# The last sequence's attention output moves into the first expert steps, and GpSimd's indirect writes follow a table

## The diff under test

The jobs `y0` to `lg` of the last sequence leave the attention block. In the expert block the normalisation stands ahead of the steps, in two banks in turn, and the rest stands between shared steps 0 to 7; routing the second half's tokens then follows in steps 6 to 16, and the sorted rows' writes start at step 17. GpSimd's order comes from a table that a function counts out at build time: up to 1.4 indirect writes a step, 0.8 of them sorted rows once the routed steps run, less where it has a power for the norm to do. The results' buffer has 28 slots in place of 24. The low parts of the 16 expert weight pieces go from VectorE to GpSimd. The second half's final normalisation (32 tiles) goes from VectorE to GpSimd too, and the mixing of that half runs four tiles in three steps from step 176, in place of a tile a step from 173. The identity and the shared weights stay in SBUF over both blocks.

```diff
+    def chained(self):
+        return 0 <= self.number - 1 < B - 1
...
-    return 0 <= number + STAGE[job] < B
+    return 0 <= number + STAGE[job] < (B - 1 if STAGE[job] == -1 else B)
...
-        yraw = [sb(f"yraw{n}", [P, NQUAD, T]) for n in range(2)]
+        yraw = [sb("yraw0", [P, NQUAD, T]), keep["yraw_last"]]
...
-MIX = ((PARTED + CSLOT + 20, 8, 5), (PARTED + NSLOT + 5, 1, 1))
+MIX = ((PARTED + CSLOT + 24, 3, 2), (PARTED + NSLOT + 8, 3, 4))
 SPLIT_AT = 8
 PAUSE = 256
-YTURN = 24
+YTURN = 28
+WRITES_FROM = 17
+LAST = {"yn": 0, "o": 2, "ln": 4, "lg": 6, "prefix": 10}
+WRITES_A_STEP, NORM_TAKES, TOKENS_A_STEP = 1.4, 0.4, 0.8
...
+def writes_by_step():
+    room, tokens, results, plan = 0.0, 0, 0, {}
+    for step in range(WRITES_FROM, len(KINDS) - DOWN):
+        made = min(max(step + DOWN - PARTED + 1, 0), NSLOT)
+        room = min(room + WRITES_A_STEP, 2.5) - NORM_TAKES * sum(mixed_at(turn, 2) is not None for turn in turns_at(step))
+        due = 2 * CT if step < PARTED else int(tokens_first + TOKENS_A_STEP * (step - PARTED + 1))
+        now = [tokens, results]
+        while room >= 1 and tokens < min(due, 2 * CT):
+            tokens, room = tokens + 1, room - 1
+        while room >= 1 and results < made:
+            results, room = results + 1, room - 1
+        if step == PARTED - 1:
+            tokens_first = tokens
+        plan[step] = (range(now[0], tokens), range(now[1], results))
+        assert made - results < YTURN - 1
+    assert (tokens, results) == (2 * CT, NSLOT)
+    return plan
...
+                def last_norm(i):
+                    view = x_ps[i % 2][:].rearrange("p (h c) -> p h c", c=VW)
+                    dve.wait_ge(S["last_ps"], i + 1)
+                    if i:
+                        dve.wait_ge(S["last_normed"], 2 * i)
+                    dve.reciprocal(last_sum[:].unsqueeze(2), view[:, :, HD:HD + 1]).then_inc(S["last_normed"], 1)
+                    dve.wait_ge(S["last_normed"], 2 * i + 1)
+                    dve.tensor_tensor(last_y[:, i], view[:, :, 0:HD], last_sum[:].unsqueeze(2).to_broadcast([P, NH, HD]),
+                                      ALU.mult).then_inc(S["last_normed"], 1)
+                def last_chain(step):
+                    if step == LAST["o"]:
+                        dve.wait_ge(S["last_ps"], QT + 2)
+                        dve.wait_ge(S["last_rows_done"], 1)
+                        dve.tensor_tensor(last_x[:].rearrange("p i c -> p (i c)"), x_ps[1][:],
+                                          last_in[:].rearrange("p i c -> p (i c)"), ALU.add).then_inc(S["last_x_done"], 1)
+                        dve.wait_ge(S["last_x_done"], 1)
+                        for i in range(QT):
+                            dve.bn_stats(last_stats[:, i, :], last_x[:, i, :]).then_inc(S["last_x_done"], 1)
+                        dve.wait_ge(S["last_x_done"], 1 + QT)
+                        for i in range(QT):
+                            dve.bn_aggr(last_mean[:, i, :], last_stats[:, i, :]).then_inc(S["last_x_done"], 1)
+                    elif step == LAST["ln"]:
+                        dve.wait_ge(S["last_rows_done"], 3)
+                        for i in range(QT):
+                            dve.tensor_scalar(last_x[:, i, :], last_x[:, i, :], last_mean[:, i, 0:1], last_rstd[:, i:i + 1],
+                                              ALU.subtract, ALU.mult).then_inc(S["last_x_done"], 1)
+                    elif step == LAST["lg"]:
+                        dve.wait_ge(S["last_ps"], QT + 4)
+                        dve.tensor_copy(logits[:, last, :], x_ps[1][:, 0:QT * NE].rearrange("p (i e) -> p i e", e=NE)) \
...
+                for i in range(QT):
+                    last_norm(i)
+                    if i == 1:
+                        for w in range(2):
+                            keep_rest(NE, w)
                 route = routing(dve, S, keep, 1, prefix)
...
+                    last_chain(step)
...
-                    if split_at(step):
-                        keep_rest(*split_at(step))
-                    if step == 1:
+                    if LAST["lg"] <= step < LAST["prefix"]:
+                        for _ in range(3):
+                            if next(route) == "top":
+                                dve.wait_ge(S["routed"], 7)
+                                dve.tensor_tensor(ratio[:], top[1][:], top[0][:], ALU.subtract).then_inc(S["exponents"], 1)
+                    elif step == LAST["prefix"] + 1:
                         dve.wait_ge(S["prefix_ps"], 2)
-                        dve.tensor_copy(prefix[:], h_ps[:]).then_inc(S["prefix_kept"], 1)
+                        dve.tensor_copy(prefix[:], x_ps[0][:]).then_inc(S["prefix_kept"], 1)
                         dve.wait_ge(S["prefix_kept"], 1)
-                    elif step < 0:
-                        next(route, None)
-                    elif 2 <= step < 10:
-                        next(route, None)
-                        next(route, None)
-                    elif 10 <= step < PARTED:
-                        next(choosing if step < 15 else weighing, None)
+                        next(route)
+                    elif LAST["prefix"] + 1 < step < WRITES_FROM:
+                        for _ in range(3):
+                            next(route, None)
+                    elif WRITES_FROM <= step < WRITES_FROM + 5:
+                        next(choosing, None)
+                    elif step == PARTED + 4:
+                        dve.tensor_tensor(expo[:], logits[:], top[0][:].unsqueeze(2).to_broadcast(by_expert),
+                                          ALU.subtract).then_inc(S["exponents"], 1)
+                    elif PARTED + 10 <= step < PARTED + 20:
+                        next(weighing, None)
...
+                    for turn in turns_at(step):
+                        normed = mixed_at(turn, NORM_LAG - 1)
+                        if normed is not None and normed < CT:
...
+                        if group == B - 1:
+                            sp.wait_ge(S["last_xT_stored"], 16)
                         sp.dma_start(group_in[group % 2][:], dram["x1T"][group]).then_inc(group_loaded[group % 2], 16)
+                    if step == STEPS[0]:
+                        sp.dma_start(last_in[:], io["x"][B - 1].rearrange("(i p) c -> p i c", p=P)).then_inc(S["last_loaded"], 16)
+                    if step == LAST["lg"] - 1:
+                        sp.wait_ge(S["last_kept"], 2)
+                        sp.dma_start(dram["x1T"][B - 1], last_T[:]).then_inc(S["last_xT_stored"], 16)
...
+                                    sp.wait_ge(y_stored[slot], 16 * -(-((chunk + 1) * CSLOT - slot) // YTURN))
...
+                def last_job(bank, srcs, signal):
+                    for i, src in enumerate(srcs):
+                        done = pe.transpose(bank[:, i * P:(i + 1) * P], src, ident[:])
+                    done.then_inc(S[signal], 1)
+                def last_chain(step):
+                    if step == LAST["yn"]:
+                        pe.wait_ge(S["last_normed"], 2 * QT)
+                        last_job(x_ps[0], [last_y[:, i].rearrange("p h d -> p (h d)") for i in range(QT)], "last_ps")
+                    elif step == LAST["o"] - 1:
+                        pe.wait_ge(S["last_kept"], 1)
+                        for i in range(QT):
+                            done = pe.matmul(x_ps[1][:, i * P:(i + 1) * P], last_T[:, i * P:(i + 1) * P], keep["wo"][:],
+                                             start=True, stop=True)
+                        done.then_inc(S["last_ps"], 1)
+                    elif step == LAST["ln"]:
+                        pe.wait_ge(S["last_x_done"], 1 + 3 * QT)
+                        last_job(x_ps[0], [last_x[:, i, :] for i in range(QT)], "last_ps")
+                    elif step == LAST["lg"] - 1:
+                        pe.wait_ge(S["last_kept"], 2)
+                        for i in range(QT):
+                            done = pe.matmul(x_ps[1][:, i * NE:(i + 1) * NE], last_T[:, i * P:(i + 1) * P], keep["gw"][:],
+                                             start=True, stop=True)
+                        done.then_inc(S["last_ps"], 1)
+                    elif step == LAST["prefix"]:
+                        pe.wait_ge(S["chosen"], 1)
...
+                for i in range(QT):
+                    if i >= 2:
+                        pe.wait_ge(S["last_normed"], 2 * (i - 1))
+                    last_job(x_ps[i % 2], [yraw[:, g, i * P:(i + 1) * P] for g in range(NQUAD)], "last_ps")
...
-                            pe.wait_ge(S["weight_rest"], 2 * (NE + 1))
+                            pe.wait_ge(S["weight_rest"], 2 * NE)
...
+                def keep_rest(e, w):
+                    pool.wait_ge(S["weight_kept"], 2 * (e + 1) + w + 1)
+                    pool.tensor_tensor(w_in[:, e, w, 1, :], raw[:, e, w, :], w_in[:, e, w, 0, :].bitcast(F32),
+                                       ALU.subtract).then_inc(S["weight_rest"], 1)
```

(121 more changed lines are left out.)

151 lines of the change are left out of this document (71 added, 80 removed).

## What the kernel has to compute

```python
# x: 16 sequences of 512 tokens, 128 channels
def attention(x):                       # 16 heads of 8
    q = x @ q_w + q_b ; k, v = split(x @ kv_w + kv_b)
    att = softmax(causal(q @ k.T / sqrt(8) + alibi))
    return (att @ v) @ o_w + o_b
x = layernorm(x + attention(x))
logits = x @ gate_w.T                   # 8 experts, the best 2, their weights made to sum to 1
shared = silu(x @ sg.T) * (x @ su.T) @ sd.T          # hidden width 352
routed = sum of 2 experts: w_e * (silu(x @ eg.T) * (x @ eu.T) @ ed.T)
out = layernorm(x + shared + routed)
```

## Baseline

| | |
|---|---|
| time, median of 3 runs | 1271.03 us (1270.96 to 1278.48) |
| the profiled execution's time; its span | 1268.95 us; 1267.2 us |
| mean granted TensorE clock | 0.948 |
| busy: PE, DVE, ACT, POOL | 1061.2, 846.5, 701.9, 714.5 us |
| PE busy from 740 to 760 us, from 760 to 780 us | 12.79 us, 6.56 us |
| the first barrier's end; first shared step; first routed step | 772.5 us; 777.45 us; 837.66 us |
| the last shared product; the span's end | about 1241 us; 1267.2 us |

### Profiler output for the unedited kernel

The page is one execution under the profiler, slowest core; times in us unless marked ns, Lnnn a source line. Parts: engine busy times, 40 slices in busy tenths (PEclk is TensorE's granted clock), DMA queues, the critical chain, the costliest instruction groups (busy, mean ns, idle before and its releaser), DMA issues. The chain is left out here.

```text
span 1267.2 us, 28982 instructions
## 1 busy us (share of the span) xinstructions
PE 1061.2 (84%) x9396; PEld 718.0 (57%) x9396; DVE 846.5 (67%) x2198; ACT 701.9 (55%) x1513; POOL 714.5 (56%) x1310
## 2 busy tenths in 40 slices
PE   1577898899899988989899875998777999999991
PEld 0243444444444434444444334887667999999881
DVE  2567888888889899788978315752222333777597
ACT  1016666666666665566666643444444677777530
POOL 0004454554445453577767751678888666788642
PEclk9958999999999998899999986999999999999996
DMA  5634434353344423544442215212222222344333
GB/s 91 76 43 70 75 68 77 70 89 63 77 82 70 92 57 47 92 84 92 87 99 60 59 32 202 62 55 66 60 65 60 65 53 75 113 123 121 101 110 91
DMA packets 124771, 100.50 MB, mean 79 GB/s; under 512 B 19952, under 2 KB 115574, under 8 KB 124178
## 3 DMA queue, kind: packets, MB, share of 16 engines
q1 hardware_dynamic: 114786, 76.55, 30.3%
q0 software_dynamic: 8704, 16.87, 4.2%
q10 hardware_dynamic: 1136, 5.23, 1.2%
HBM read 37.88 MB, written 35.79 MB: 58 GB/s over the span
## 5 line engine op out<-in xcount | busy, mean ns | idle before, releaser
L709 ACT ACTIVATE probs<-scores 128x512 f32<-128x512 f32 x640 | 346.3, 599 | 108.1 <-PE scores L622 105.0
L772 POOL TENSOR_SCALAR_AFFINE_SELECT probs<-probs 128x256 f32<-128x256 f32 (+1 forms) x640 | 235.6, 381 | 252.2 <-ACT probs L709 242.0
L599 PE MATMUL maxed<-kstack,qstack 52*128 52x128 bf16 (+3 forms) x1152 | 225.2, 300 | 71.6 <-DMA kstack<-parts 38.3
L622 PE MATMUL scores<-qstack,kstack 64*128 64x128 bf16 (+3 forms) x1024 | 237.5, 304 | 42.3 <-ACT probs L709 16.8
L1147 DVE TENSOR_TENSOR e_hid<-e_gate,e_up_ps 128x352 f32<-128x352 f32 (+2 forms) x192 | 107.3, 559 | 202.4 <-ACT e_gate L1378 121.9
L919 DVE TENSOR_REDUCE maxA<-maxed 128x4 f32<-128x512 f32 x256 | 165.4, 682 | 83.3 <-PE maxed L606 81.9
L638 PE MATMUL pv<-probs,vaug 128*32 128x512 f32 (+3 forms) x2048 | 197.0, 458 | 2.9 <-POOL probs L772 2.9
L1448 POOL DMA_INDIRECT y_tokens<-e_raw,e_row_i x144 | 144.6, 1004 | 77.6 <-ACT e_raw L1400 45.1
L919 DVE TENSOR_REDUCE maxB<-maxed 128x4 f32<-128x512 f32 x256 | 162.2, 679 | 5.0 <-PE maxed L606 4.9
L604 PE MATMUL maxed<-causal,halves 64*128 64x256 bf16 (+1 forms) x640 | 160.1, 261 | 0.0
L622 PEld LDWEIGHTS scores<-qstack,kstack 64*128 64x128 bf16 x1024 | 75.9, 94 | 147.5 <-ACT probs L709 82.9
(11 more groups left out here) (161 smaller groups left out, 1870.7 us busy)
## 6 DMA issues: line engine op xcount, KB each, us to landing
qstack<-parts SPq DMA_DIRECT2D x192, 64.0 KB
kstack<-parts SPq DMA_DIRECT2D x192, 64.0 KB
x_sorted<-zeros SPq DMA_DIRECT2D x16, 580.5 KB
e_xs<-x_sorted SPq DMA_DIRECT2D x144, 64.5 KB
e_raw<-y_tokens SPq DMA_DIRECT2D x64, 128.0 KB
xin<-in_x SPq DMA_DIRECT2D x16, 256.0 KB, 3.1
xres<-in_x SPq DMA_DIRECT2D x16, 256.0 KB
x1T_all<-ynT SPq DMA_DIRECT2D x16, 256.0 KB
```

Of the source, the lines that this page charges most:

```text
L599: pe.matmul(bank[:, at:at + (k1 - k0) * P], q[rows, slot, i * P:(i + 1) * P], ks[rows, slot, k0 * P:k1 * P], start=first, stop=False, skip ...
L622: last = pe.matmul(scores[st.at(0, SEQ_UNITS, n) % SB][:, col:col + width], ks[rows, slot, kt * P:(kt + 1) * P], q[rows, slot, kt * P:T], ...
L709: act.activation(probs[g % 2][:, u * T:(u + 1) * T], scores[st.at(0, SEQ_UNITS, UNITS * g + u) % SB][:], ACT.Exp).then_inc(S["exp_done"], 1)
L772: pool.affine_select(out=view, in_=view, compare_op=ALU.is_ge, fill=0.0, base=0, pattern=pattern, channel_multiplier=-1).then_inc(S["maske ...
```

## Timing with the edit

Slower: a run takes 1.3% more time than it did.

The changed kernel takes 1288.02 us (median of 10, 1284.37 to 1293.51) beside 1272.26 us before (10 runs). The ratio is 1.0126, with a 95% interval of 1.01 to 1.0152. 1220 us had been forecast.

A forecast was written before the change was run, and what follows sets the result against it. Between the blocks a chain of single jobs was taken to bound, in the slow routed steps GpSimd's writes at 2.94 us a step. The terms, 19 - 6 + 33 + 5 = 51 us, gave 1220 us, range 1205 to 1240.

The forecast's parts named there:

- The earlier start of the shared steps: Between the blocks: with the jobs moved, the first shared step comes at about 758.5 us, 19 us earlier.
- Its own terms: At the barrier: it ends about 2.6 us behind 750.7 us, and the first shared step follows 4.8 us later.
- A longer shared stage: Shared steps: some 5 us of transposes and products move in, and GpSimd gets 16 weight subtractions; charged 6 us.
- The step that failed: Routed steps: at 1.4 writes a step GpSimd needs 2.06 us, just under PE; 33 us kept as gain.
- The waste: Slow routed steps before the change: 43 sorted rows still left, times 0.84 us, 36 us lost.
- A wait of 3 us for the last sorted rows: Near step 92, where sorted rows end and the second half's loads start: 3 us charged.
- The tail: Behind the last product: two or three fewer tiles remain and VectorE loses one operation a tile; 5 us gained.
- The rival named: Routed steps: GpSimd stays the bound near 2.9 us a step, ScalarE waits; about 1272 us, within 1% given 0.03.

## Afterwards

### Why the prediction was wrong

The main cause of the loss: in the routed steps GpSimd issues its indirect DMA writes back to back, most of them 1.46 to 1.49 us after the one before, and while it does so the steps of all engines stretch from 2.08 us to 3.57 us (3.08 us in the kernel before). There are 12 more such writes to get out than before, and they come thicker: 2.27 a step and not 2. With the last sequence's work in the second block its tokens are routed later, so only 9 of the second half's 64 sorted rows, not 21, are written in the shared steps. In the kernel before, with nothing changed but that start (step 18 in place of step 10), the shared steps were 0.6 us shorter, the routed ones from step 64 to 96 15 us longer, and the time rose from 1272.07 to 1286.16 us, about as much as the whole change costs. In the changed kernel, with only the memset ahead of each write doubled, the same stretch of steps fell from 3.57 to 2.13 us each, and the whole to 1270.56 us in one run; with GpSimd held to its table by a wait on TensorE's step it was 1265.53 us, 22.5 us less.

- The earlier start of the shared steps was forecast at 19 us. It is 18 us, from 26.7 us between the last attention output and the first shared product to 8.7 us. This step was right. (Its own terms, 2.6 and 4.8 us behind 750.7 us, add up to 758.1 us and not to 758.5, which changes nothing.)
- A longer shared stage was charged with 6 us, most of it for the transposes and products that move in. It grew by 5.5 us, so the size was right, but in part by luck: up to the last shared step the stage grew by only 0.7 us, and the rest goes with a wait of 5.1 us at the first routed step for the last weight part from GpSimd. With these parts back on VectorE the stage is 3.7 us shorter.
- The step that failed: 33 us were to come from the routed steps, because a table of 1.4 writes a step would need 2.06 us of GpSimd's time, just under TensorE's step. The slow stretch got 18 us longer. It was wrong in two places. First, the table was taken for a rate. It is only an order; without a wait the engine took 2.27 writes a step and wrote each result as soon as it was made. Second, the price was taken to be GpSimd's time (two writes at 1.47 us make a step of 2.94 us, which happened to fit the 2.92 us read from 900 to 1000 us; that window ends in fast steps, and the slow ones took 3.08 us). With memsets of the same length in place of the row writes a step took 2.13 us with GpSimd busy for 64 of 78 us. What costs is indirect writes with too little room between them: later in that kernel, in a train of 35 result writes 1.46 us apart, four steps took 7.5 us each. The waste itself was put too low with 36 us: steps 28 to 80 of the kernel before took 154.8 us, where 52 steps of 2.08 us would take 108.2.

  The Trainium skill, in Perfetto Trace Analysis, section DMA Instruction — SWDGE (GPSIMD), says that the profiled end of such an instruction is when its descriptors are made, not when the data has moved. The trace agrees: a write shown for 0.97 us from 908.40 us let the next instruction, which waits for its landing, start only at 910.80 us, 2.4 us after its start, as the timeline of GpSimd in the changed kernel has it:

```profile
908.40 0.97 POOL L340 DMA_INDIRECT x_sorted<-x_all,place_best  x1 [0.17 <-issue]
910.80 0.24 POOL L1578 COPY x_all<-ids 128x32 f32<-128x32 f32 x1 [1.44 <-DMA x_sorted<-x_all,place_best]
```

- A wait of 3 us for the last sorted rows was charged. In the changed kernel it did not come, since GpSimd ran ahead (the last row was issued in step 68). With the longer memset it did, TensorE standing 7.6 us before the first late load; steps 88 to 96 grew by 21.6 us in all, with 15.4 us of waits of ScalarE for places in the results' buffer ahead of it.
- The tail was to give 5 us and cost 10. Two fewer tiles do remain behind TensorE's last product, 13 in place of 15, as forecast. But a wait on the way was missed: GpSimd's list puts the powers for the last norm between results, so the engine idled 23.45 us before the first power and wrote the last result late; the sync queue, in order, held the next groups' loads behind its wait, and four shared steps took 16.1 us in place of 9.4. With results written as they are made, once the rows are placed, these steps took 10.2 us and the ratio fell from 1.0126 to 1.0072. At the very end a tile costs GpSimd 1.54 us (0.84 us for the normalisation, 0.56 us for the power and small gaps), where the chain of VectorE and GpSimd took 1.22 us a tile before: the end is 3.1 us longer. The moved operation is 0.33 us on VectorE. Rows of the changed kernel's end:

```profile
1276.46 0.56 POOL L1613 TENSOR_TENSOR e_rstd<-e_var_eps,e_minus_half 128x1 f32<-128x1 f32 x1
1277.19 0.84 POOL L1618 TENSOR_SCALAR e_raw<-e_raw,e_mean_var,e_rstd 128x128 f32<-128x128 f32 x1 [0.18 <-POOL e_rstd L1613]
1278.00 0.56 POOL L1613 TENSOR_TENSOR e_rstd<-e_var_eps,e_minus_half 128x1 f32<-128x1 f32 x1
```

The sum of these terms by the traces is -18 + 5.5 + 18 + 7 + 3 = 15.5 us, beside 15.8 us between the medians; from the kept output to the end the two profiles are 16.4 us apart. The range, 1205 to 1240 us, rested on the routed steps. The rival named (GpSimd stays the bound, falls behind its table, and ScalarE waits for places for its results) had the right engine and the wrong way: GpSimd ran ahead of the table, and ScalarE had no such wait.

### What to carry to other kernels

An order counted out at build time is no pace: an engine without a wait on the consumer's progress runs its list as fast as its inputs come, and takes its costs to the worst place. When two engines slow together, take the instruction's effect away and keep its time (memsets of the same length) before its busy time is taken for the bound; a fit of the step to the busy time proves nothing. And before work moves behind a barrier, ask what its result gates: here 18 us at the barrier were paid for with 12 writes that slid from a cheap stretch to a dear one.

### What the hardware showed that was not expected

Indirect DMA writes of 128 rows from GpSimd hold up the other engines when they follow each other closely, and the price is no smooth one. In the windows of the same routed steps, the share of writes that started within 1.6 us of the one before was 93% in the changed kernel (3.57 us a step), 85% in the kernel before (3.08 us), 68% with the wait on TensorE's step (2.51 us) and none with the longer memset (2.13 us), where the closest two starts were 1.67 us apart. The unbroken train of 35 writes 1.46 us apart went with 7.5 us a step. The step does not follow from the number of writes: with the longer memset 1.23 writes a step cost nearly nothing. The DMA engines were 21% busy in the slow stretch and moved 60 GB/s. The timeline of ScalarE in the changed kernel shows the form it takes: starts about a microsecond late, for which the profile names no engine of this core:

```profile
907.70 0.28 ACT L1509 ACTIVATE e_xT<-e_x_ps 128x128 fp32r<-128x128 f32 x1 [1.06 <-remote]
908.45 0.49 ACT L1517 ACTIVATE e_hT<-e_h_ps 128x384 f32<-128x384 f32 x1 [0.48 <-remote]
909.94 0.28 ACT L1527 ACTIVATE e_raw<-e_y_ps 128x128 f32<-128x128 f32 x1 [1.00 <-remote]
```

The instructions of ScalarE and VectorE are not longer in the slow stretch, they start later. Two of ScalarE's groups, first in the slow window of the changed kernel and then in that with the longer memset, have the same mean (0.28 and 0.49 us), and VectorE's hidden product took 0.52 us in both. Only the idle time before them differs, and most of it is what the profile puts down to no engine of this core:

```profile
L1517 ACT ACTIVATE e_hT<-e_h_ps 128x384 f32<-128x384 f32 x36 | 17.7, 492 | 15.2 <-remote 12.2 <-PE e_h_ps L1455 1.9 <-issue 0.8
...
L1527 ACT ACTIVATE e_raw<-e_y_ps 128x128 f32<-128x128 f32 x36 | 10.0, 278 | 28.0 <-remote 20.6 <-PE e_y_ps L1467 6.6 <-issue 0.7
```

```profile
L1517 ACT ACTIVATE e_hT<-e_h_ps 128x384 f32<-128x384 f32 x37 | 18.2, 491 | 1.8
...
L1527 ACT ACTIVATE e_raw<-e_y_ps 128x128 f32<-128x128 f32 x36 | 10.0, 278 | 6.3 <-PE e_y_ps L1467 3.4 <-issue 2.9
```

The Trainium skill, in SBUF — State Buffer, section SBUF: two separate sides, says that engine ports and the DMA's ports are disjoint, so that a transfer and a compute instruction do not slow each other. The durations here agree with it. The steps still stretch, by the late starts. By which path the writes hold these up is open; no run here tells it. The granted clock falls with it: 0.92 of its upper level (2.4 GHz) over the slow stretch, in which TensorE stood idle for 36 of 132 us, and 1.00 over the same steps with the longer memset.
